# An attention and LUT-MLP layer on one core: low halves of the first two groups by a subtraction on TensorE and a copy on ScalarE, a smaller share of GpSimd, and new orders of work

## Chip, cores and metric

One core of a Trainium2 chip. The metric is the device time of one execution in microseconds, the median of several runs.

## What is computed

A block over 2048 tokens of width 256: layer norm, attention to 64 latent keys per head (16 heads, softmax over the 4 largest logits), a residual, then an MLP whose weights are looked up in a table of 16 values, and a second residual. `Wk` is not used.

```python
Q, V = (h @ Wq.T + bq), (h @ Wv.T + bv)          # h = layernorm(x), split into 16 heads of 16
attn_logits = einsum('bhtd,lhd->bhtl', Q, latent) / sqrt(16)
topk_logits, topk_idx = top_k(attn_logits, 4)
weighted = einsum('bhtk,bhtkd->bhtd', softmax(topk_logits), latent_h[..., topk_idx])
x = x + layernorm((weighted + V) @ Wo.T + bo)
gate, up = layernorm(x) @ lut[gate_idx].T, layernorm(x) @ lut[up_idx].T    # 688 wide
x = x + layernorm((silu(gate) * up) @ lut[down_idx].T)
```

## The kernel before

The tokens are worked on in eight groups of 256 (two tiles of 128). Each float32 operand of a product is split into a high half (fp32r) and a low half, and a product is three matmuls: high by high, high by low, low by high. For the activations `xT`, `q`, `attn` and `rT` ScalarE (ACT) copies the high half out of PSUM, and VectorE (DVE) then makes the low half from PSUM minus the high half. The MLP weights are made inside the kernel in nine pieces: DVE compares repeated indices with the table's positions (`one_hot`), TensorE (PE) multiplies by the values (`look_up`), and their high and low halves are taken by ACT, with PE's subtraction between (`weights_rest`). GpSimd (POOL) normalises, shifts and scales the logits' exponentials, masks them in tile 0 of each group, and makes the low halves of the hidden layer. Each engine runs one hand-written order in which several groups are in flight; semaphores join them.

Of the kernel before, what the change touches and what calls it, by code (L numbers as in the profile page):

```python
# [58 lines left out]
POOL_PICKS = {(0, 0), (1, 0), (2, 0), (3, 0), (4, 0), (5, 0), (6, 0), (7, 0)}  # L59


def build(nc, x_d, wq_d, bq_d, wv_d, bv_d, wo_d, bo_d, lb_d, lw_d, lut_d, idx_d, out_d):
    ctx = ExitStack()
    with ctx:
# [84 lines left out]
        X = ps("X", [P, KC, GT])  # L149
# [41 lines left out]
        s_xThi = sem("xT_hi")  # L191
        s_xTlo = sem("xT_lo")
        s_q = sem("q_in_psum")
        s_qhi = sem("q_hi")
        s_qlo = sem("q_lo")
# [15 lines left out]
        s_ahi = sem("attn_hi")  # L211
        s_alo = sem("attn_lo")
# [4 lines left out]
        s_rThi = sem("rT_hi")  # L217
        s_rTlo = sem("rT_lo")
# [50 lines left out]
        def _(sp):  # L269
# [26 lines left out]
            repeat_indices(2)  # L296
            sp.dma_start(lw[:, :, :], lw_d.rearrange("p (j n) -> p j n", j=J)).then_inc(s_lw, 16)
            sp.dma_start(w32[:, 2, :, :], wo_d.rearrange("(c p) n -> p c n", p=P)).then_inc(s_wo, 16)
            for r in (0, BO_LO):
                sp.dma_start(bo32[r:r + 1, :], bo_d.rearrange("(a n) -> a n", a=1)).then_inc(s_wo, 16)  # L300
            repeat_indices(3)
            load_x(2)
            repeat_indices(4)
            repeat_indices(5)
            load_x(3)
            repeat_indices(6)
            repeat_indices(7)
            repeat_indices(8)
# [6 lines left out]
        def _(pe):  # L315
# [25 lines left out]

            def q(g):
                pe.wait_ge(s_xTlo, g + 1)
                if g == 0:
                    pe.wait_ge(s_wlo["wq"], 1)
                if g == 1:
                    pe.wait_ge(s_lg, 2)
                after(pe, s_pTs, NT * (g - 2) + 2)
                for m in range(KC):
                    for c in range(KC):  # L350
                        last = split3(Q[:, m, :],
                                      [w[:, 0, c, m * P:(m + 1) * P] for w in (whi, wlo)],
                                      [w[:, g % 2, c, :] for w in (xThi, xTlo)], m == 0 and c == 0, c == KC - 1)
                last.then_inc(s_q, 1)

# [43 lines left out]

            def attn_out(g):  # L400
# [11 lines left out]
            def turn_residual(g):  # L412
                pe.wait_ge(s_rn, g + 1)
                turn(X, rn, s_rT)

# [69 lines left out]
            turn_x(1)  # L485
            weights_rest(0)
            look_up(1, 2)
            look_up(1, 3)
            look_up(2, 0)
            look_up(2, 1)  # L490
            look_up(2, 2)
            weights_rest(1)
            look_up(2, 3)
            q(1)
            look_up(3, 0)
            look_up(3, 1)
            weights_rest(2)
            logits(1, 0)
            look_up(3, 2)
            v(0)  # L500
            logits(1, 1)
            look_up(3, 3)
            look_up(4, 0)
            look_up(4, 1)
            weights_rest(3)
            look_up(4, 2)
            turn_probs(0, 0)
            look_up(4, 3)
            turn_probs(0, 1)
            weights_rest(4)  # L510
            look_up(5, 0)
            look_up(5, 1)
            look_up(5, 2)
            weigh(0)
            turn_x(2)
            look_up(5, 3)
            weights_rest(5)
            attn_out(0)
            q(2)
            look_up(6, 0)  # L520
            look_up(6, 1)
            look_up(6, 2)
            look_up(6, 3)
            logits(2, 0)
            logits(2, 1)
            turn_residual(0)
            weights_rest(6)
            gate_up(0, 0)
            look_up(7, 0)
            turn_probs(1, 0)  # L530
            v(1)
            gate_up(0, 1)
            turn_probs(1, 1)
            look_up(7, 1)
            look_up(7, 2)
            turn_x(3)
            weigh(1)
            gate_up(0, 2)
            look_up(7, 3)
            q(3)  # L540
            gate_up(0, 3)
            weights_rest(7)
            attn_out(1)
            logits(3, 0)
            logits(3, 1)
            gate_up(0, 4)
            look_up(8, 0)
            turn_probs(2, 0)
            look_up(8, 1)
            look_up(8, 2)  # L550
            turn_x(4)
            look_up(8, 3)
            turn_residual(1)
            turn_probs(2, 1)
            gate_up(0, 5)
            v(2)
            weigh(2)
            weights_rest(8)
            gate_up(1, 0)
            q(4)  # L560
            down(0, 0)
            gate_up(1, 1)
            down(0, 1)
            attn_out(2)
            down(0, 2)
            logits(4, 0)
            gate_up(1, 2)
            down(0, 3)
            gate_up(1, 3)
            logits(4, 1)  # L570
            turn_probs(3, 0)
            gate_up(1, 4)
            down(0, 4)
            turn_residual(2)
            down(0, 5)
            turn_x(5)
            turn_probs(3, 1)
            gate_up(1, 5)
            v(3)
            gate_up(2, 0)  # L580
            weigh(3)
            down(1, 0)
            gate_up(2, 1)
            attn_out(3)
            down(1, 1)
            q(5)
            gate_up(2, 2)
            down(1, 2)
            logits(5, 0)
            down(1, 3)  # L590
            gate_up(2, 3)
            down(1, 4)
            turn_probs(4, 0)
            down(1, 5)
            logits(5, 1)
            gate_up(2, 4)
            turn_residual(3)
            turn_probs(4, 1)
            gate_up(2, 5)
            v(4)  # L600
            turn_x(6)
            weigh(4)
            down(2, 0)
            gate_up(3, 0)
            q(6)
            down(2, 1)
            attn_out(4)
            gate_up(3, 1)
# [4 lines left out]
            down(2, 4)  # L613
            turn_probs(5, 0)
            down(2, 5)
            logits(6, 1)
            gate_up(3, 3)
            turn_residual(4)
            gate_up(3, 4)
            turn_probs(5, 1)  # L620
            v(5)
            gate_up(3, 5)
            weigh(5)
            turn_x(7)
            down(3, 0)
            gate_up(4, 0)
            q(7)
            gate_up(4, 1)
            attn_out(5)
            logits(7, 0)  # L630
            down(3, 1)
            gate_up(4, 2)
            down(3, 2)
            turn_probs(6, 0)
            gate_up(4, 3)
            logits(7, 1)
# [8 lines left out]
            gate_up(5, 0)  # L645
            weigh(6)
            gate_up(5, 1)
            down(4, 0)
            attn_out(6)
            down(4, 1)  # L650
            down(4, 2)
            gate_up(5, 2)
            down(4, 3)
            turn_probs(7, 0)
            down(4, 4)
            gate_up(5, 3)
            down(4, 5)
            turn_residual(6)
            turn_probs(7, 1)
            gate_up(5, 4)  # L660
            v(7)
            down(5, 0)
            gate_up(5, 5)
            weigh(7)
            gate_up(6, 0)
            down(5, 1)
            attn_out(7)
            down(5, 2)
            gate_up(6, 1)
            down(5, 3)  # L670
            down(5, 4)
            gate_up(6, 2)
            down(5, 5)
            gate_up(6, 3)
            turn_residual(7)
            gate_up(6, 4)
            down(6, 0)
            down(6, 1)
            gate_up(6, 5)
            down(6, 2)  # L680
            gate_up(7, 0)
            down(6, 3)
            gate_up(7, 1)
            down(6, 4)
# [13 lines left out]
        def _(act):  # L698
# [29 lines left out]

            def q_hi(g):
                act.wait_ge(s_q, g + 1)  # L730
                biased(qhi, Q, 0, s_qhi)

# [31 lines left out]
            def attn_hi(g):  # L764
                act.wait_ge(s_a, g + 1)
                biased(ahi, X, 1, s_ahi)

# [34 lines left out]
            def rT_hi(g):  # L802
                act.wait_ge(s_rT, g + 1)
                after(act, s_gu, NC * (g - 1))
                first_part(rThi[:, g % 2, :, :], X[:, :, :], s_rThi)

# [77 lines left out]
            wv_hi()  # L884
            ffn_weights_hi(0)
            xT_hi(1)
            logits(0, 1)
            ffn_weights_lo(0)
            ffn_weights_hi(1)
            centre_wo()  # L890
            top_exps(0, 0)
            wo_hi()
            q_hi(1)
            ffn_weights_lo(1)
            exps(0, 0)
            mean_x(2)
            squares_x(2)
            ffn_weights_hi(2)
            top_exps(0, 1)
            ffn_weights_lo(2)  # L900
            mean_x(3)
            squares_x(3)
            logits(1, 0)
            exps(0, 1)
            ffn_weights_hi(3)
            logits(1, 1)
            ffn_weights_lo(3)
            ffn_weights_hi(4)
            probs_turned(0, 0)
            probs_turned(0, 1)  # L910
            mean_x(4)
            top_exps(1, 0)
            attn_hi(0)
            ffn_weights_lo(4)
            ffn_weights_hi(5)
            exps(1, 0)
            xT_hi(2)
            squares_attn(0)
            ffn_weights_lo(5)
            top_exps(1, 1)  # L920
            q_hi(2)
            squares_residual(0)
            centre_down(6)
            logits(2, 0)
            ffn_weights_hi(6)
            rT_hi(0)
            exps(1, 1)
            ffn_weights_lo(6)
            tanh(0, 0)
            squares_x(4)  # L930
            mean_x(5)
            logits(2, 1)
            probs_turned(1, 0)
            tanh(0, 1)
            top_exps(2, 0)
            probs_turned(1, 1)
            h_hi(0, 0)
            xT_hi(3)
            exps(2, 0)
            attn_hi(1)  # L940
# [1058 lines left out]
```

## Time and profile before

| | us |
|---|---|
| median of 3 runs | 246.93 (245.06 to 248.8) |
| the profiled execution | 245.92 |
| its span in the trace | 244.1 |
| busy: PE | 217.1 (89%) |
| busy: DVE | 203.8 (83%) |
| busy: POOL | 193.3 (79%) |
| busy: ACT | 159.7 (65%) |
| chain that ended last: PE, POOL, DVE, ACT | 48%, 22%, 13%, 8% of the span |

```profile
## 2 busy tenths in 40 slices
PE   0599739989799989998999999999999998999991
DVE  4689999999999989998999899889999955446451
ACT  2248873686677868987587765768648627654541
POOL 6766929478999899799989999989898895275441
PEclk9999977999799999999999999999999999999997
```

Each digit is a fortieth of the span (6.1 us), in tenths of it busy; PEclk is TensorE's granted clock in tenths of full speed. Times in a chain are those of the work followed back from the last instruction to what released it.

### The profile page before, as it was taken

To read this page: it belongs to the slowest core of one execution; us is meant where nothing else is said; L and a number is where in the kernel's file an instruction comes from. 1 tells how busy PE (TensorE), PEld (TensorE's weight loads), DVE (VectorE), ACT (ScalarE), POOL (GpSimd) and SP (SyncE) were. 2 spreads that over 40 slices of the span, in tenths; PEclk is the share of its full clock that TensorE was granted. 3 is DMA by queue.
4 is the path that set the end of the run, shared out by engine and by line. 5 is a ranking of instruction groups with operands and counts; after the bars stand their busy time and mean duration, and the time that the engine had idled before them with its cause. 6 is when DMAs were issued, how large, how long until landed. Compare 5 with 4: busy or idle time off the path is not lost.

```text
span 244.1 us, 6242 instructions
## 1 busy us (share of the span) xinstructions
PE 217.1 (89%) x2057; PEld 185.1 (76%) x2057; DVE 203.8 (83%) x1059; ACT 159.7 (65%) x421; POOL 193.3 (79%) x226
## 2 busy tenths in 40 slices
PE   0599739989799989998999999999999998999991
PEld 0454426655587948998899989989999988899990
DVE  4689999999999989998999899889999955446451
ACT  2248873686677868987587765768648627654541
POOL 6766929478999899799989999989898895275441
PEclk9999977999799999999999999999999999999997
DMA  6985563413000000000100010010001001001011
GB/s 153 228 222 133 105 164 101 87 24 68 0 4 0 3 0 5 0 0 4 43 3 0 3 46 1 4 43 3 1 3 43 1 4 43 3 0 43 3 43 43
DMA packets 8099, 10.23 MB, mean 42 GB/s; under 512 B 1282, under 2 KB 7044, under 8 KB 8068
## 3 DMA queue, kind: packets, MB, share of 16 engines
q1 hardware_dynamic: 7540, 8.73, 12.9%
q0 software_dynamic: 528, 1.11, 3.3%
q8 instruction: 16, 0.26, 0.5%
q14 instruction: 15, 0.12, 0.2%
HBM read 5.52 MB, written 2.10 MB: 31 GB/s over the span
## 4 chain that ended last, share of the span: by engine, by line
PE 48%; POOL 22%; DVE 13%; ACT 8%; issue 4%; DMA 2%; SPq 1%; POOLq 0%; DVEq 0%; ACTq 0%
PE GU L319 6%; PE GU L321 5%; PE GU L320 5%; POOL rn L1678 5%; POOL pr L1718 5%; POOL pr L1713 4%; DVE hot L1257 3%; DVE m L1204 3%; PE LP L376 3%; PE GU L462 3%; PE X L396 3%; PE LP L367 3%; PE Y L462 2%; DMA pT<-lb_in 2%; PE X L319 2%
## 5 line engine op out<-in xcount | busy, mean ns | idle before, releaser
L319 PE MATMUL GU<-rThi,fhi 128*128 128x256 f32 x176 | 52.0, 295 | 2.0 <-DVE rTlo L1137 1.1
L321 PE MATMUL GU<-rThi,flo 128*128 128x256 f32 x176 | 50.0, 284 | 0.0
L320 PE MATMUL GU<-rTlo,fhi 128*128 128x256 f32 x176 | 49.9, 284 | 0.0
L1725 POOL TENSOR_TENSOR hlo<-gates,hhi 128x256 fp32r<-128x256 f32 (+1 forms) x48 | 35.1, 736 | 11.7 <-ACT hhi L704 11.5
L1204 DVE MAX8 m<-lg 128x8 f32<-128x68 f32 x256 | 37.3, 214 | 0.5 <-ACT lg L739 0.5
L319 PEld LDWEIGHTS GU<-rThi,fhi 128*128 128x128 f32 x176 | 33.5, 191 | 4.8 <-DVE gates L1247 1.9
L1718 POOL TENSOR_TENSOR pr<-pr,r 128x1024 f32<-128x1024 f32 x16 | 31.2, 1948 | 3.5 <-DVE r L1227 3.4
L321 PEld LDWEIGHTS GU<-rThi,flo 128*128 128x128 f32 x176 | 33.6, 191 | 0.0
L320 PEld LDWEIGHTS GU<-rTlo,fhi 128*128 128x128 f32 x176 | 33.6, 191 | 0.0
L1257 DVE TENSOR_SCALAR hot<-rep,sought 128x2048 bf16<-128x2048 bf16 (+1 forms) x36 | 28.8, 831 | 1.4 <-DMA rep<-rep 1.4
L810 ACT ACTIVATE gates<-GU 128x256 f32<-128x256 f32 (+1 forms) x48 | 18.0, 378 | 17.0 <-PE GU L321 16.9
L1239 DVE SCALAR_TENSOR_TENSOR gates<-gates,GU 128x256 f32<-128x256 f32 (+1 forms) x48 | 19.7, 411 | 11.1 <-ACT gates L810 11.0
L1216 DVE MATCH_REPLACE8 marked<-m,lg 128x64 f32<-128x64 f32 x128 | 25.2, 208 | 0.0
L1216 DVE MATCH_REPLACE8 marked<-e,lg 128x64 f32<-128x64 f32 x128 | 25.2, 207 | 0.0
L1247 DVE TENSOR_TENSOR gates<-gates,GU 128x256 f32<-128x256 f32 (+1 forms) x48 | 19.9, 415 | 6.1 <-POOL hlo L1725 5.3
L704 ACT ACTIVATE hhi<-gates 128x256 fp32r<-128x256 f32 (+1 forms) x48 | 19.6, 416 | 7.2 <-DVE gates L1247 7.0
L739 ACT ACTIVATE lg<-LP 128x1024 f32<-128x1024 f32 x16 | 16.4, 1026 | 10.9 <-PE LP L367 10.8
L319 PE MATMUL Y<-fhi,hhi 128*128 128x256 f32 x80 | 23.3, 291 | 0.0
L320 PE MATMUL Y<-flo,hhi 128*128 128x256 f32 x80 | 22.6, 282 | 0.0
L321 PE MATMUL Y<-fhi,hlo 128*128 128x256 f32 x80 | 22.4, 281 | 0.0
L1713 POOL TENSOR_TENSOR pr<-pr,marked 128x1024 f32<-128x1024 f32 x8 | 19.2, 2395 | 0.6 <-DVE marked L1216 0.4
L462 PE MATMUL Y<-hot,pick 128*32 128x512 bf16 (+1 forms) x288 | 17.9, 381 | 1.4 <-ACT flo L711 1.4
(144 smaller groups left out, 675.6 us busy)
## 6 DMA issues: line engine op xcount, KB each, us to landing
rep<-rep SPq DMA_DIRECT2D x24, 128.0 KB, 2.5
out<-rep SPq DMA_DIRECT2D x8, 256.0 KB, 2.1
rep<-idx_in POOLq DMA_DIRECT2D x8, 128.0 KB, 3.8
x<-x_in SPq DMA_DIRECT2D x1, 1024.0 KB, 8.0
x<-x_in SPq DMA_DIRECT2D x2, 256.0 KB, 3.8
x<-x_in SPq DMA_DIRECT2D x1, 512.0 KB, 4.8
pT<-wq_in SPq DMA_DIRECT2D x1, 256.0 KB, 3.9
pT<-lb_in SPq DMA_DIRECT2D x1, 256.0 KB, 5.6
```

Source lines behind the costliest of these rows:

```text
L319: pe.matmul(out, lh, rh, start=first, stop=False, skip_group_check=True)
L320: pe.matmul(out, lh, rl, start=False, stop=False, skip_group_check=True)
L321: return pe.matmul(out, ll, rh, start=False, stop=last, skip_group_check=True)
L462: last = pe.matmul(bank_of(i)[b * RB:(b + 1) * RB, 0:w], pick[:, s, p, :], hot[:, s, b, 0:w], start=s == 0 and p == 0, stop=s == STEPS - 1 ...
L1204: last = dve.max(m8[t][:, h, :], lg[t][:, h, :])
L1216: last = dve.match_replace(marked[t][:, h, :], values[t][:, h, :], lg[t][:, h, 0:L], mark)
L1239: dve.scalar_tensor_tensor(ga[0:rows, f % 2, :], th[0:rows, f % 2, :], 1.0, GU[f % 2][0:rows, 0, :], ALU.add, ALU.mult).then_inc(s_ga, 1)
L1247: dve.tensor_tensor(h32[0:rows, f % 2, :], ga[0:rows, f % 2, :], GU[f % 2][at:at + rows, u, :], ALU.mult).then_inc(s_h, 1)
L1257: dve.tensor_scalar(hot[:, s, :, 0:w], rep[:, i % SLOTS, :, 0:w], sought[:, s:s + 1], None, ALU.is_equal)\
L1713: pool.tensor_tensor(pr[t][:, :, :], pr[t][:, :, :], marked[t][:, :, :], ALU.mult).then_inc(s_pr[t], 1)
L1718: pool.tensor_tensor(pr[t][:, :, :], pr[t][:, :, :], r4[t][:, :].rearrange("p (h a) -> p h a", a=1).broadcast_to([P, H, L]), ALU.mult)\
L1725: pool.tensor_tensor(hlo[0:rows, f, :], h32[0:rows, f % 2, :], hhi[0:rows, f, :].bitcast(F32), ALU.subtract).then_inc(s_hlo, 1)
```

## The change

1. In groups 0 and 1 the low halves of `xT`, `q`, `attn` and `rT` are made another way: PE takes the high half off in PSUM with a matmul by the negative identity, and ACT copies what is left. Groups 2 to 7 keep DVE's subtraction.
2. POOL masks the exponentials of tile 0 in groups 0 to 3 only; in groups 4 to 7 DVE does it, and so marks the places of the top four in the form that this needs.
3. The orders on all engines are new: in the first part the attention of groups 0 and 1 stands earlier relative to the look-ups of the MLP weights, and SyncE repeats the indices of piece 1 ahead of the second load of `x`.

```diff
-POOL_PICKS = {(0, 0), (1, 0), (2, 0), (3, 0), (4, 0), (5, 0), (6, 0), (7, 0)}
+POOL_PICKS = {(0, 0), (1, 0), (2, 0), (3, 0)}
...
             repeat_indices(0)
+            repeat_indices(1)
             load_x(1)
-            repeat_indices(1)
+            repeat_indices(2)
...
+            def x_rest(g):
+                if g == 0:
+                    pe.wait_ge(s_neg, 1)
+                pe.wait_ge(s_xThi, g + 1)
+                take_off(XT[:, :, :], xThi[:, g % 2, :, :], s_xTng)
...
             turn_x(0)
+            x_rest(0)
             q(0)
             look_up(0, 0)
+            q_rest(0)
             look_up(0, 1)
             look_up(0, 2)
+            logits(0, 0)
             look_up(0, 3)
-            logits(0, 0)
             logits(0, 1)
...
+            def xT_lo(g):
+                act.wait_ge(s_xTng, g + 1)
+                first_part(xTlo[:, g % 2, :, :], XT, s_xTlo)
...
             wq_hi()
+            xT_hi(0)
+            xT_lo(0)
             blocks_hi()
-            xT_hi(0)
+            q_hi(0)
             mean_x(1)
+            q_lo(0)
             squares_x(1)
-            q_hi(0)
...
             lut_parts()
-            xT_lo(0)
+            negative_identity()
             one_hot(0, 0)
...
-            negative_identity()
-            q_lo(0)
...
             top(0, 0, 2)
-            one_hot(2, 0)
-            one_hot(2, 1)
-            one_hot(2, 2)
             top(0, 0, 3)
-            one_hot(2, 3)
             top(0, 1, 0)
             top(0, 1, 1)
-            xT_lo(1)
             top(0, 1, 2)
+            sums(0, 0)
+            reciprocals(0, 0)
             top(0, 1, 3)
-            one_hot(3, 0)
...
```

## Rows read from the trace of the kernel before

**Rows 1.** Busy time by window: us, PE, PEld, DVE, ACT, POOL, clock, DMA share, GB/s.
```profile
0.00:20.00 20.00, 10.92 (x112) 6.92 (x112) 13.61 (x52) 7.71 (x18) 13.48 (x29) 1.00 0.82 200
20.00:40.00 20.00, 13.90 (x154) 7.73 (x147) 20.00 (x105) 15.62 (x43) 13.66 (x12) 0.83 0.59 137
40.00:60.00 20.00, 18.55 (x253) 12.15 (x253) 19.86 (x94) 12.54 (x33) 14.70 (x17) 1.00 0.28 55
...
140.00:160.00 20.00, 20.00 (x184) 18.73 (x183) 18.51 (x113) 13.22 (x37) 19.45 (x21) 1.00 0.05 16
```

**Rows 2.** Costliest groups by line and shape, the whole span.
```profile
L1140 DVE SCALAR_TENSOR_TENSOR qlo<-LP,bqv,qhi 128x256 fp32r<-128x256 f32 x16 | 7.0, 476 | 0.9 <-ACT qhi L721 0.9
L1137 DVE TENSOR_TENSOR xTlo<-LP,xThi 128x512 fp32r<-128x512 f32 x8 | 5.5, 685 | 0.9 <-ACT xThi L704 0.8
L333 PE MATMUL Y<-fhi,neg 128*128 128x512 f32 x5 | 2.4, 478 | 0.0
```

**Rows 3.** The same view, POOL's masking; DVE's form of it follows.
```profile
L1713 POOL TENSOR_TENSOR pr<-pr,marked 128x1024 f32<-128x1024 f32 x8 | 19.2, 2395 | 0.6 <-DVE marked L1216 0.4
...
L1232 DVE SCALAR_TENSOR_TENSOR pr<-marked,pr 128x1024 f32<-128x1024 f32 x8 | 10.1, 1265 | 0.3
```

More of the change, by code:

```diff
@@ L485, in _ @@
             turn_x(1)
+            look_up(1, 2)
+            x_rest(1)
             weights_rest(0)
-            look_up(1, 2)
+            q(1)
+            v(0)
             look_up(1, 3)
+            q_rest(1)
+            logits(1, 0)
             look_up(2, 0)
             look_up(2, 1)
+            turn_probs(0, 0)
+            logits(1, 1)
+            weights_rest(1)
             look_up(2, 2)
-            weights_rest(1)
             look_up(2, 3)
-            q(1)
+            turn_probs(0, 1)
@@ L495, in _ @@
+            weights_rest(2)
             look_up(3, 0)
+            weigh(0)
             look_up(3, 1)
-            weights_rest(2)
-            logits(1, 0)
+            attn_rest(0)
+            turn_x(2)
             look_up(3, 2)
-            v(0)
-            logits(1, 1)
             look_up(3, 3)
+            attn_out(0)
+            q(2)
+            weights_rest(3)
             look_up(4, 0)
             look_up(4, 1)
-            weights_rest(3)
+            logits(2, 0)
+            logits(2, 1)
@@ L506, in _ @@
             look_up(4, 2)
-            turn_probs(0, 0)
+            turn_residual(0)
+            turn_probs(1, 0)
+            residual_rest(0)
             look_up(4, 3)
-            turn_probs(0, 1)
-            weights_rest(4)
[L511 to L515, printed above, removed]
+            look_up(5, 0)
+            gate_up(0, 0)
+            look_up(5, 1)
+            turn_probs(1, 1)
+            look_up(5, 2)
+            weights_rest(4)
@@ L516, in _ @@
             look_up(5, 3)
+            v(1)
             weights_rest(5)
-            attn_out(0)
-            q(2)
+            weigh(1)
             look_up(6, 0)
+            turn_x(3)
             look_up(6, 1)
+            attn_rest(1)
             look_up(6, 2)
             look_up(6, 3)
-            logits(2, 0)
-            logits(2, 1)
-            turn_residual(0)
+            attn_out(1)
+            gate_up(0, 1)
             weights_rest(6)
-            gate_up(0, 0)
+            gate_up(0, 2)
@@ L546, in _ @@
             gate_up(0, 4)
+            turn_probs(2, 0)
             look_up(8, 0)
-            turn_probs(2, 0)
+            residual_rest(1)
             look_up(8, 1)
+            turn_probs(2, 1)
+            turn_x(4)
+            v(2)
+            gate_up(0, 5)
+            weigh(2)
             look_up(8, 2)
-            turn_x(4)
+            gate_up(1, 0)
             look_up(8, 3)
[L553 to L556, printed above, removed]
@@ L557, in _ @@
-            weigh(2)
+            q(4)
+            attn_out(2)
             weights_rest(8)
-            gate_up(1, 0)
-            q(4)
+            gate_up(1, 1)
             down(0, 0)
-            gate_up(1, 1)
+            gate_up(1, 2)
             down(0, 1)
-            attn_out(2)
+            logits(4, 0)
             down(0, 2)
-            logits(4, 0)
-            gate_up(1, 2)
+            logits(4, 1)
             down(0, 3)
+            turn_probs(3, 0)
+            down(0, 4)
@@ L569, in _ @@
+            down(0, 5)
+            turn_residual(2)
             gate_up(1, 3)
-            logits(4, 1)
-            turn_probs(3, 0)
+            turn_probs(3, 1)
+            v(3)
             gate_up(1, 4)
-            down(0, 4)
-            turn_residual(2)
-            down(0, 5)
+            weigh(3)
             turn_x(5)
-            turn_probs(3, 1)
+            down(1, 0)
             gate_up(1, 5)
-            v(3)
+            down(1, 1)
+            attn_out(3)
+            q(5)
@@ L580, in _ @@
+            down(1, 2)
             gate_up(2, 0)
-            weigh(3)
-            down(1, 0)
+            down(1, 3)
             gate_up(2, 1)
-            attn_out(3)
-            down(1, 1)
-            q(5)
+            logits(5, 0)
+            down(1, 4)
             gate_up(2, 2)
[L588 to L593, printed above, removed]
             down(1, 5)
             logits(5, 1)
+            gate_up(2, 3)
@@ L613, in _ @@
             down(2, 4)
+            logits(6, 1)
+            down(2, 5)
             turn_probs(5, 0)
-            down(2, 5)
-            logits(6, 1)
             gate_up(3, 3)
             turn_residual(4)
+            turn_probs(5, 1)
             gate_up(3, 4)
-            turn_probs(5, 1)
             v(5)
+            turn_x(7)
+            weigh(5)
             gate_up(3, 5)
-            weigh(5)
-            turn_x(7)
             down(3, 0)
@@ L632, in _ @@
             gate_up(4, 2)
+            logits(7, 1)
+            turn_probs(6, 0)
             down(3, 2)
-            turn_probs(6, 0)
             gate_up(4, 3)
-            logits(7, 1)
             down(3, 3)
@@ L653, in _ @@
             down(4, 3)
+            gate_up(5, 3)
+            down(4, 4)
+            down(4, 5)
+            gate_up(5, 4)
+            turn_residual(6)
             turn_probs(7, 0)
[L655 to L658, printed above, removed]
+            gate_up(5, 5)
+            down(5, 0)
+            down(5, 1)
+            gate_up(6, 0)
             turn_probs(7, 1)
-            gate_up(5, 4)
             v(7)
-            down(5, 0)
-            gate_up(5, 5)
+            down(5, 2)
             weigh(7)
[L665 to L669, printed above, removed]
             down(5, 3)
             down(5, 4)
+            down(5, 5)
+            attn_out(7)
+            gate_up(6, 1)
             gate_up(6, 2)
-            down(5, 5)
+            down(6, 0)
             gate_up(6, 3)
+            down(6, 1)
+            gate_up(6, 4)
             turn_residual(7)
-            gate_up(6, 4)
-            down(6, 0)
-            down(6, 1)
             gate_up(6, 5)
             down(6, 2)
+            down(6, 3)
             gate_up(7, 0)
-            down(6, 3)
+            down(6, 4)
             gate_up(7, 1)
-            down(6, 4)
             down(6, 5)
@@ L877, in _ @@
             wq_hi()
+            xT_hi(0)
+            xT_lo(0)
             blocks_hi()
-            xT_hi(0)
+            q_hi(0)
             mean_x(1)
+            q_lo(0)
             squares_x(1)
-            q_hi(0)
             logits(0, 0)
             wv_hi()
+            logits(0, 1)
+            xT_hi(1)
+            top_exps(0, 0)
             ffn_weights_hi(0)
-            xT_hi(1)
-            logits(0, 1)
+            xT_lo(1)
             ffn_weights_lo(0)
+            exps(0, 0)
@@ L889, in _ @@
+            centre_wo()
+            top_exps(0, 1)
+            mean_x(2)
+            q_hi(1)
+            exps(0, 1)
+            q_lo(1)
+            logits(1, 0)
+            squares_x(2)
             ffn_weights_hi(1)
-            centre_wo()
-            top_exps(0, 0)
             wo_hi()
-            q_hi(1)
+            logits(1, 1)
+            probs_turned(0, 0)
+            ffn_weights_hi(2)
             ffn_weights_lo(1)
-            exps(0, 0)
-            mean_x(2)
-            squares_x(2)
@@ L916, in _ @@
-            exps(1, 0)
-            xT_hi(2)
+            probs_turned(0, 1)
+            mean_x(3)
+            top_exps(1, 0)
+            ffn_weights_lo(2)
+            attn_hi(0)
+            exps(1, 0)
+            attn_lo(0)
+            xT_hi(2)
+            top_exps(1, 1)
+            ffn_weights_hi(3)
+            squares_x(3)
             squares_attn(0)
-            ffn_weights_lo(5)
-            top_exps(1, 1)
+            exps(1, 1)
             q_hi(2)
             squares_residual(0)
+            mean_x(4)
@@ L923, in _ @@
+            logits(2, 0)
+            ffn_weights_lo(3)
+            rT_hi(0)
+            rT_lo(0)
+            probs_turned(1, 0)
+            logits(2, 1)
+            tanh(0, 0)
+            ffn_weights_hi(4)
+            probs_turned(1, 1)
+            ffn_weights_hi(5)
+            squares_x(4)
+            top_exps(2, 0)
+            ffn_weights_lo(4)
+            ffn_weights_lo(5)
+            attn_hi(1)
+            exps(2, 0)
+            attn_lo(1)
             centre_down(6)
-            logits(2, 0)
+            h_hi(0, 0)
@@ L925, in _ @@
             ffn_weights_hi(6)
-            rT_hi(0)
-            exps(1, 1)
+            squares_attn(1)
+            xT_hi(3)
             ffn_weights_lo(6)
-            tanh(0, 0)
-            squares_x(4)
+            tanh(0, 1)
+            top_exps(2, 1)
             mean_x(5)
[L932 to L940, printed above, removed]
@@ L941, in _ @@
-            top_exps(2, 1)
+            squares_residual(1)
+            q_hi(3)
             centre_down(7)
+            ffn_weights_hi(7)
             tanh(0, 2)
-            ffn_weights_hi(7)
-            q_hi(3)
+            exps(2, 1)
+            h_hi(0, 1)
+            logits(3, 0)
+            rT_hi(1)
             ffn_weights_lo(7)
-            exps(2, 1)
-            squares_attn(1)
-            logits(3, 0)
-            squares_x(5)
-            tanh(0, 3)
-            h_hi(0, 1)
-            squares_residual(1)
@@ L954, in _ @@
-            probs_turned(2, 0)
-            tanh(0, 4)
             h_hi(0, 2)
             logits(3, 1)
-            rT_hi(1)
+            probs_turned(2, 0)
+            tanh(0, 3)
+            rT_lo(1)
+            tanh(0, 4)
+            probs_turned(2, 1)
+            top_exps(3, 0)
             h_hi(0, 3)
-            probs_turned(2, 1)
+            squares_x(5)
+            h_hi(0, 4)
             tanh(0, 5)
+            xT_hi(4)
+            exps(3, 0)
+            attn_hi(2)
+            tanh(1, 0)
@@ L979, in _ @@
+            tanh(1, 1)
+            q_hi(4)
+            exps(3, 1)
             h_hi(1, 0)
             tanh(1, 2)
-            exps(3, 1)
-            h_hi(1, 1)
-            mean_x(7)
-            squares_residual(2)
-            tanh(1, 3)
-            probs_turned(3, 0)
-            logits(4, 1)
+            mean_x(6)
+            logits(4, 0)
+            squares_residual(2)
+            logits(4, 1)
+            squares_x(6)
+            squares_down(0)
+            rT_hi(2)
+            probs_turned(3, 0)
@@ L988, in _ @@
+            tanh(1, 3)
+            top_exps(4, 0)
+            mean_x(7)
+            probs_turned(3, 1)
+            h_hi(1, 1)
+            h_hi(1, 2)
+            attn_hi(3)
             tanh(1, 4)
-            h_hi(1, 2)
-            rT_hi(2)
-            squares_down(0)
-            top_exps(4, 0)
+            exps(4, 0)
             h_hi(1, 3)
+            tanh(1, 5)
+            xT_hi(5)
+            exps(4, 1)
+            top_exps(4, 1)
+            squares_attn(3)
+            q_hi(5)
@@ L1023, in _ @@
-            tanh(2, 5)
+            h_hi(2, 4)
             xT_hi(6)
-            h_hi(2, 4)
-            top_exps(5, 1)
-            exps(5, 0)
             attn_hi(4)
             h_hi(2, 5)
+            top_exps(5, 1)
             tanh(3, 0)
-            exps(5, 1)
             q_hi(6)
-            squares_attn(4)
-            logits(6, 0)
             tanh(3, 1)
             h_hi(3, 0)
+            squares_attn(4)
+            exps(5, 1)
+            logits(6, 0)
             squares_residual(4)
-            h_hi(3, 1)
@@ L1059, in _ @@
             h_hi(3, 5)
+            squares_attn(5)
             tanh(4, 1)
-            squares_attn(5)
+            h_hi(4, 0)
             logits(7, 0)
+            exps(6, 1)
             squares_residual(5)
-            h_hi(4, 0)
+            tanh(4, 2)
+            probs_turned(6, 0)
+            logits(7, 1)
+            tanh(4, 3)
             h_hi(4, 1)
-            tanh(4, 2)
-            logits(7, 1)
             h_hi(4, 2)
-            tanh(4, 3)
             tanh(4, 4)
-            probs_turned(6, 0)
             top_exps(7, 0)
@@ L1383, in _ @@
-            mark(1, 1, 0)
-            top(2, 0, 0)
-            reciprocals(1, 1)
-            top(2, 0, 1)
-            rT_lo(0)
-            mark(1, 1, 1)
-            top(2, 0, 2)
-            mark(1, 1, 2)
-            top(2, 0, 3)
-            mark(1, 1, 3)
+            mark(1, 0, 2)
+            mark(1, 0, 3)
+            xT_lo(2)
+            sums(1, 1)
+            one_hot(4, 0)
+            mark(1, 1, 0)
+            one_hot(4, 1)
+            add_attn(0)
+            q_lo(2)
+            mark(1, 1, 1)
@@ new lines, in _ @@
+            reciprocals(1, 1)
+            mark(1, 1, 2)
+            one_hot(4, 2)
+            one_hot(4, 3)
+            mark(1, 1, 3)
+            top(2, 0, 0)
+            top(2, 0, 1)
+            one_hot(5, 0)
+            one_hot(5, 1)
+            one_hot(5, 2)
+            probs(1, 1)
+            one_hot(5, 3)
+            top(2, 0, 2)
+            top(2, 0, 3)
+            one_hot(6, 0)
+            one_hot(6, 1)
+            gate(0, 0)
+            one_hot(6, 2)
+            top(2, 1, 0)
@@ L1393, in _ @@
+            sums(2, 0)
+            top(2, 1, 1)
+            top(2, 1, 2)
+            hidden(0, 0)
+            reciprocals(2, 0)
+            one_hot(6, 3)
+            mark(2, 0, 0)
+            mark(2, 0, 1)
+            top(2, 1, 3)
+            one_hot(7, 0)
             one_hot(7, 1)
             one_hot(7, 2)
-            probs(1, 1)
-            top(2, 1, 0)
-            top(2, 1, 1)
-            top(2, 1, 2)
-            top(2, 1, 3)
-            gate(0, 0)
-            mark(2, 0, 0)
@@ L1414, in _ @@
+            reciprocals(2, 1)
+            mark(2, 1, 1)
             gate(0, 2)
-            q_lo(3)
-            sums(2, 1)
             hidden(0, 2)
-            reciprocals(2, 1)
-            mark(2, 1, 0)
-            one_hot(8, 1)
-            mark(2, 1, 1)
+            mark(2, 1, 2)
+            mark(2, 1, 3)
+            top(3, 0, 0)
+            top(3, 0, 1)
+            top(3, 0, 2)
+            probs(2, 1)
             one_hot(8, 2)
-            add_attn(1)
-            top(3, 0, 0)
@@ L1444, in _ @@
-            mark(3, 0, 0)
-            gate(1, 0)
+            top(3, 1, 0)
+            gate(0, 4)
+            hidden(0, 3)
+            hidden(0, 4)
+            sums(3, 0)
+            top(3, 1, 1)
+            reciprocals(3, 0)
+            top(3, 1, 2)
+            top(3, 1, 3)
+            one_hot(8, 3)
+            mark(3, 0, 0)
+            xT_lo(4)
+            attn_lo(2)
+            sums(3, 1)
+            gate(0, 5)
             hidden(0, 5)
             mark(3, 0, 1)
-            attn_lo(2)
@@ L1457, in _ @@
             gate(1, 1)
-            hidden(1, 1)
-            reciprocals(3, 1)
-            top(4, 0, 0)
-            mark(3, 1, 2)
-            add_attn(2)
-            top(4, 0, 1)
-            gate(1, 2)
-            hidden(1, 2)
+            q_lo(4)
+            mark(3, 1, 2)
+            reciprocals(3, 1)
+            gate(1, 2)
+            add_attn(2)
+            mark(3, 1, 3)
+            top(4, 0, 0)
+            top(4, 0, 1)
+            hidden(1, 1)
             top(4, 0, 2)
-            mark(3, 1, 3)
             probs(3, 1)
             top(4, 0, 3)
-            gate(1, 3)
-            hidden(1, 3)
             top(4, 1, 0)
-            gate(1, 4)
-            hidden(1, 4)
+            top(4, 1, 1)
             rT_lo(2)
             add_down(0)
-            top(4, 1, 1)
+            gate(1, 3)
+            hidden(1, 2)
             top(4, 1, 2)
+            mark(4, 0, 0)
             top(4, 1, 3)
+            sums(4, 0)
+            mark(4, 0, 1)
+            mark(4, 0, 2)
+            hidden(1, 3)
+            mark(4, 0, 3)
+            attn_lo(3)
+            gate(1, 4)
+            mark(4, 1, 0)
+            xT_lo(5)
+            reciprocals(4, 0)
+            mark(4, 1, 1)
+            mark(4, 1, 2)
+            hidden(1, 4)
             gate(1, 5)
             hidden(1, 5)
-            mark(4, 0, 0)
-            sums(4, 0)
+            q_lo(5)
+            add_attn(3)
+            sums(4, 1)
             gate(2, 0)
-            reciprocals(4, 0)
-            mark(4, 0, 1)
-            attn_lo(3)
-            xT_lo(5)
+            reciprocals(4, 1)
+            probs(4, 0)
             hidden(2, 0)
-            mark(4, 0, 2)
-            mark(4, 0, 3)
-            sums(4, 1)
-            mark(4, 1, 0)
-            add_attn(3)
-            q_lo(5)
             gate(2, 1)
+            mark(4, 1, 3)
             hidden(2, 1)
-            mark(4, 1, 1)
-            gate(2, 2)
-            reciprocals(4, 1)
             top(5, 0, 0)
@@ L1503, in _ @@
             top(5, 0, 2)
-            mark(4, 1, 2)
+            probs(4, 1)
+            gate(2, 2)
+            top(5, 0, 3)
             hidden(2, 2)
-            top(5, 0, 3)
-            mark(4, 1, 3)
-            probs(4, 1)
+            add_down(1)
+            mark(5, 0, 0)
+            sums(5, 0)
             gate(2, 3)
+            rT_lo(3)
+            mark(5, 0, 1)
             top(5, 1, 0)
+            top(5, 1, 1)
+            top(5, 1, 2)
             hidden(2, 3)
-            rT_lo(3)
-            add_down(1)
-            top(5, 1, 1)
             gate(2, 4)
-            sums(5, 0)
-            top(5, 1, 2)
+            top(5, 1, 3)
+            reciprocals(5, 0)
+            mark(5, 0, 2)
+            hidden(2, 4)
+            mark(5, 0, 3)
+            mark(5, 1, 0)
+            xT_lo(6)
             gate(2, 5)
-            reciprocals(5, 0)
-            hidden(2, 4)
-            top(5, 1, 3)
             hidden(2, 5)
-            xT_lo(6)
-            mark(5, 0, 0)
-            mark(5, 0, 1)
+            mark(5, 1, 1)
+            attn_lo(4)
+            mark(5, 1, 2)
+            gate(3, 0)
             sums(5, 1)
-            attn_lo(4)
-            mark(5, 0, 2)
-            gate(3, 0)
-            mark(5, 0, 3)
+            hidden(3, 0)
+            q_lo(6)
             reciprocals(5, 1)
-            mark(5, 1, 0)
-            q_lo(6)
-            hidden(3, 0)
-            mark(5, 1, 1)
-            mark(5, 1, 2)
+            probs(5, 0)
+            gate(3, 1)
+            mark(5, 1, 3)
             add_attn(4)
-            gate(3, 1)
             top(6, 0, 0)
+            hidden(3, 1)
             top(6, 0, 1)
-            mark(5, 1, 3)
-            hidden(3, 1)
             top(6, 0, 2)
+            top(6, 0, 3)
+            gate(3, 2)
             probs(5, 1)
-            gate(3, 2)
             hidden(3, 2)
             add_down(2)
-            top(6, 0, 3)
+            mark(6, 0, 0)
             rT_lo(4)
+            gate(3, 3)
             top(6, 1, 0)
+            sums(6, 0)
+            hidden(3, 3)
             top(6, 1, 1)
-            gate(3, 3)
+            top(6, 1, 2)
+            top(6, 1, 3)
             gate(3, 4)
-            hidden(3, 3)
-            top(6, 1, 2)
-            sums(6, 0)
-            top(6, 1, 3)
-            reciprocals(6, 0)
-            mark(6, 0, 0)
             hidden(3, 4)
@@ L1606, in _ @@
             attn_lo(6)
-            reciprocals(7, 1)
-            mark(7, 0, 3)
-            hidden(5, 0)
-            mark(7, 1, 0)
-            mark(7, 1, 1)
-            gate(5, 1)
-            mark(7, 1, 2)
-            add_attn(6)
-            hidden(5, 1)
-            gate(5, 2)
-            mark(7, 1, 3)
-            probs(7, 1)
-            hidden(5, 2)
-            rT_lo(6)
-            add_down(4)
-            gate(5, 3)
-            gate(5, 4)
-            hidden(5, 3)
-            hidden(5, 4)
+            mark(7, 0, 3)
+            mark(7, 1, 0)
+            hidden(5, 0)
+            gate(5, 1)
+            sums(7, 1)
+            mark(7, 1, 1)
+            mark(7, 1, 2)
+            hidden(5, 1)
+            add_attn(6)
+            gate(5, 2)
+            hidden(5, 2)
+            mark(7, 1, 3)
+            reciprocals(7, 1)
+            gate(5, 3)
+            probs(7, 0)
+            hidden(5, 3)
+            add_down(4)
+            gate(5, 4)
+            rT_lo(6)
+            hidden(5, 4)
+            probs(7, 1)
             gate(5, 5)
@@ L1641, in _ @@
             hidden(6, 4)
+            rT_lo(7)
             gate(6, 5)
```

449 lines of the change are left out of this document (197 added, 252 removed).

## The prediction

> From about 80 us on TensorE is the bound: in the stretch from 140 to 160 us it is busy all of 20.00 us [rows 1]. Relief of DVE or POOL there buys almost nothing. Time can be won in the first 60 us, where TensorE is busy 43.4 us and idle 16.6; between 20 and 60 us DVE works without a pause (39.86 of 40), and TensorE's clock falls to 0.83 in the stretch from 20 to 40 us [rows 1].
>
> The change takes from DVE, in exactly this part, the low halves of two groups: four operations of 685 ns and eight of 476 ns (those of the attention and the residual are alike), together 6.5 us [rows 2]. It adds to TensorE eight subtractions of 478 ns, 3.8 us [rows 2], and as many copies to ACT, which was busy 28.2 of the same 40 us [rows 1]. POOL loses four maskings of 2395 ns, 9.6 us; DVE gains four of 1265 ns, 5.1 us, where it has 1.5 us free in 20 [rows 1, 3]. Beside a full TensorE this neither wins nor costs much.
>
> So the sum: TensorE has 3.8 us more work; its idle time at the start should shrink by nearly DVE's 6.5 us, since the look-ups and the logits are fed earlier and the low half of q no longer stands behind one-hots on DVE; the denser start may give back about 0.5 us of slow clock. That makes 3.8 - 6.5 - 0.5 = -3.2 us, from 246.9 to 243.7 us.
>
> The strongest way to the other side: the chain through ACT is longer than that through DVE (copy, subtraction, copy), ACT's queue delays it further, and the early gaps stay, while TensorE pays its 3.8 us and DVE's added 5.1 us opens gaps in groups 4 to 7; then it ends at 252.5 us.
>
> Predicted: 243.7 us, range 239.5 to 248.3; faster by over 2% 0.30, within 2% 0.61, slower by over 2% 0.09.

## The result and the profile after

| | before | after |
|---|---|---|
| median | 246.51 us (4 runs) | 254.17 us (4 runs, 252.97 to 254.56) |
| ratio | | 1.032, 95% interval 1.026 to 1.039 |
| span of the profiled execution | 244.1 us | 252.8 us |
| PE busy / idle in the span | 217.1 / 27.0 us | 222.4 / 30.4 us |
| DVE busy | 203.8 us | 211.6 us |
| POOL busy | 193.3 us | 181.9 us |

The change makes the kernel slower by 7.7 us. Of the 8.7 us by which the span grows, 5.3 are more busy time of TensorE (PE) and 3.4 more idle time. The medians below leave out two executions that stand far from the others of their kernels, one of 713.8 us and one of 307.9 us, in which TensorE's granted clock read 0.65 from 14.5 us on.

Busy time by window of the kernel after, which answers to [rows 1] (us, PE, PEld, DVE, ACT, POOL, clock, DMA share, GB/s):

```profile
0.00:20.00 20.00, 9.12 (x54) 5.04 (x54) 10.36 (x42) 7.28 (x18) 10.80 (x27) 1.00 0.91 197
20.00:40.00 20.00, 17.31 (x175) 10.75 (x169) 17.88 (x102) 15.23 (x37) 13.64 (x13) 0.91 0.39 87
40.00:60.00 20.00, 13.72 (x136) 8.52 (x133) 19.94 (x91) 11.97 (x28) 13.69 (x13) 0.83 0.32 81
...
140.00:160.00 20.00, 19.55 (x174) 18.17 (x173) 19.20 (x116) 13.06 (x30) 17.09 (x22) 1.00 0.05 15
```

PE is idle 19.9 us in the first 60 us, where it was idle 16.6. The stretch from 20 to 40 us is better filled, that from 40 to 60 us has lost 4.8 us of work, and the slow clock has moved there. The late window is full in both kernels.

Groups by line and shape of the kernel after; they answer to [rows 2] and [rows 3], with three groups added that show where the time went:

```profile
L1194 DVE SCALAR_TENSOR_TENSOR qlo<-LP,bqv,qhi 128x256 fp32r<-128x256 f32 x12 | 5.2, 477 | 0.4 <-ACT qhi L751 0.4
L1191 DVE TENSOR_TENSOR xTlo<-LP,xThi 128x512 fp32r<-128x512 f32 x6 | 4.1, 684 | 0.3 <-ACT xThi L734 0.2
L337 PE MATMUL LP<-qhi,neg 128*128 128x512 f32 x2 | 1.3, 650 | 1.3 <-ACT qhi L751 1.3
L337 PE MATMUL LP<-xThi,neg 128*128 128x512 f32 x2 | 1.3, 628 | 1.7 <-ACT xThi L734 1.7
L337 PE MATMUL X<-ahi,neg 128*128 128x512 f32 x2 | 1.0, 502 | 0.4 <-ACT ahi L751 0.4
L337 PE MATMUL X<-rThi,neg 128*128 128x512 f32 x2 | 1.0, 496 | 0.0
L1763 POOL TENSOR_TENSOR pr<-pr,marked 128x1024 f32<-128x1024 f32 x4 | 9.9, 2483 | 0.9 <-DVE marked L1270 0.8
L1286 DVE SCALAR_TENSOR_TENSOR pr<-marked,pr 128x1024 f32<-128x1024 f32 x12 | 15.7, 1310 | 0.5 <-POOL pr L1768 0.4
...
L1311 DVE TENSOR_SCALAR hot<-rep,sought 128x2048 bf16<-128x2048 bf16 x32 | 34.7, 1115 | 8.3 <-DMA rep<-rep 4.8 <-PE GU L484 3.2 <-PE Y L484 0.3
L1311 DVE TENSOR_SCALAR hot<-rep,sought 128x1024 bf16<-128x1024 bf16 x4 | 2.6, 680 | 0.0
L1194 DVE SCALAR_TENSOR_TENSOR bo<-bo,nm_o,bohi 1x256 fp32r<-1x256 f32 x1 | 2.9, 2922 | 0.0
```

The eight subtractions cost TensorE 4.6 us. The surprise is in the last three lines. The same one-hots took 27.1 us in the kernel before, as its own row shows, and one row of 256 elements, the low half of the output bias, took 0.47:

```profile
L1257 DVE TENSOR_SCALAR hot<-rep,sought 128x2048 bf16<-128x2048 bf16 x32 | 27.1, 875 | 1.4 <-DMA rep<-rep 1.4
```

Take the mean of all 36 one-hots (831 ns before, 1067 ns after) times 36, and add that row: the same work takes 30.4 us of DVE before and 41.3 us after. (The records of neighbours overlap a little, so these sums lie about 1 us above the busy times.) That is 10.9 us more, where the change took 6.5 us away.

### The profile page after: what moved, and what is told of

Same layout as the page of the kernel before. It is cut to its first block, busy times and chain, and to the rows that moved or that the text cites. A ratio compares the mean times of both kernels' runs of the same rounds, so it can differ in the third digit from the quotient of the medians.

```text
span 252.8 us, 6256 instructions
## 1 busy us (share of the span) xinstructions
PE 222.4 (88%) x2065; PEld 186.8 (74%) x2065; DVE 211.6 (84%) x1051; ACT 166.1 (66%) x433; POOL 181.9 (72%) x222
## 4 chain that ended last, share of the span: by engine, by line
PE 54%; DVE 21%; POOL 10%; ACT 4%; DMA 4%; issue 4%; SPq 0%; POOLq 0%; DVEq 0%; ACTq 0%
DVE marked L1270 6%; PE GU L323 6%; PE GU L325 6%; PE GU L324 6%; DVE hot L1311 5%; PE LP L390 4%; PE Y L484 4%; DVE m L1258 4%; POOL rn L1728 3%; PE X L410 3%; PE Y L323 3%; PE GU L484 2%; PE Y L324 2%; PE Y L325 2%; DMA rep<-idx_in 2%
## 5 line engine op out<-in xcount | busy, mean ns | idle before, releaser
L323 PE MATMUL GU<-rThi,fhi 128*128 128x256 f32 x176 | 51.2, 291 | 1.9 <-DVE gates L1301 1.8
L1775 POOL TENSOR_TENSOR hlo<-gates,hhi 128x256 fp32r<-128x256 f32 (+1 forms) x48 | 35.8, 751 | 16.2 <-ACT hhi L734 15.7
L1311 DVE TENSOR_SCALAR hot<-rep,sought 128x2048 bf16<-128x2048 bf16 (+1 forms) x36 | 37.3, 1067 | 8.3 <-DMA rep<-rep 4.8
L1768 POOL TENSOR_TENSOR pr<-pr,r 128x1024 f32<-128x1024 f32 x16 | 30.5, 1908 | 11.8 <-DVE r L1281 7.3
L1270 DVE MATCH_REPLACE8 marked<-m,lg 128x64 f32<-128x64 f32 x192 | 37.8, 209 | 0.0
L1258 DVE MAX8 m<-lg 128x8 f32<-128x68 f32 x256 | 36.3, 212 | 0.0
L1748 POOL TENSOR_TENSOR pr<-lg,m 128x1024 f32<-128x1024 f32 x12 | 23.7, 1975 | 0.0
L390 PE MATMUL LP<-ident,pr 128*128 128x128 f32 x128 | 18.3, 289 | 5.6 <-DVE pr L1286 5.6
L390 PEld LDWEIGHTS LP<-ident,pr 128*128 128x128 f32 x128 | 15.4, 150 | 7.7 <-DVE pr L1286 6.5
```

What stands on the lines that cost most here:

```text
L323: pe.matmul(out, lh, rh, start=first, stop=False, skip_group_check=True)
L390: last = pe.transpose(LP[t][:, j * P:(j + 1) * P], pr[t][:, 2 * j:2 * j + 2, :].rearrange("p h l -> p (h l)"), ident[:, :])
L1258: last = dve.max(m8[t][:, h, :], lg[t][:, h, :])
L1270: last = dve.match_replace(marked[t][:, h, :], values[t][:, h, :], lg[t][:, h, 0:L], mark)
L1311: dve.tensor_scalar(hot[:, s, :, 0:w], rep[:, i % SLOTS, :, 0:w], sought[:, s:s + 1], None, ALU.is_equal)\
L1748: pool.tensor_tensor(dst, lg[t][:, :, 0:L], m8[t][:, :, K_TOP:K_TOP + 1].broadcast_to([P, H, L]), ALU.subtract)\
```

## What held DVE

The timeline of the kernel after (start, duration in us), first DVE without its many short searches, then POOL, then PE around its longest gap:

```profile
31.10 2.32 DVE L1311 TENSOR_SCALAR hot<-rep,sought 128x2048 bf16<-128x2048 bf16 x1
...
42.51 0.87 DVE L1194 SCALAR_TENSOR_TENSOR wlo<-pT,nm_o,whi 128x256 fp32r<-128x256 f32 x2
43.41 2.92 DVE L1194 SCALAR_TENSOR_TENSOR bo<-bo,nm_o,bohi 1x256 fp32r<-1x256 f32 x1
46.36 1.47 DVE L1286 SCALAR_TENSOR_TENSOR pr<-marked,pr 128x1024 f32<-128x1024 f32 x1
...
73.83 2.10 DVE L1311 TENSOR_SCALAR hot<-rep,sought 128x2048 bf16<-128x2048 bf16 x1
```

```profile
30.97 1.90 POOL L1768 TENSOR_TENSOR pr<-pr,r 128x1024 f32<-128x1024 f32 x1
...
43.48 0.41 POOL L1756 TENSOR_TENSOR e<-m 128x128 f32<-128x128 f32 x1
43.84 1.93 POOL L1748 TENSOR_TENSOR lg<-lg,m 128x1024 f32<-128x1024 f32 x1
...
73.00 2.38 POOL L1748 TENSOR_TENSOR lg<-lg,m 128x1024 f32<-128x1024 f32 x1
```

```profile
40.78 1.48 PE L484 MATMUL GU<-hot,pick 128*32 128x512 bf16 x24
47.89 1.97 PE L390 MATMUL LP<-ident,pr 128*128 128x128 f32 x8 [5.62 <-DVE pr L1286]
```

Add start and duration. POOL's operations end at 32.87, 45.77 and 75.38 us; DVE's end at 33.42, 46.33 and 75.93, each time 0.55 to 0.56 us later. A one-hot of full width that meets nothing takes 0.74 to 0.75 us. So DVE's operation does not run slowly: the rows fit one that waits until POOL's has ended, and then runs. This text calls that a hold. The Trainium skill, page "SBUF — State Buffer", section "SBUF: two separate sides", says that DVE and GpSimd share one pair of SBUF ports as an exclusive lock, for DVE operations in a two-port mode, or with two inputs from SBUF when the GpSimd operation reads SBUF too; the one that starts first has it, and "the other fully blocks". The ends above agree. Which of the two started first the rows do not always settle: the held row's record begins 0.07 us ahead of POOL's.

The masking of tile 1 of group 0 stands behind the held row. It ends at 47.83 us, and PE, whose next work is to turn those probabilities, is idle for 5.62 us.

## Experiments

Ratios are to the kernel before, run on the same chip beside each; 95% intervals in brackets.

### The subtraction alone

```diff
 (orders and GpSimd share of the kernel before, but negative_identity() ahead of the first one-hot on DVE)
+x_rest / q_rest / attn_rest / residual_rest for g = 0, 1    (PE)
+xT_lo / q_lo / attn_lo / rT_lo for g = 0, 1                 (ACT)
-xT_lo / q_lo / attn_lo / rT_lo for g = 0, 1                 (DVE)
```

> The kernel before, with its own orders and its own share of GpSimd, and only the low halves of groups 0 and 1 moved to a subtraction on TensorE and a copy on ScalarE. Theory A (the new orders cost the time: they bring the one-hots of DVE under the 1024-wide operations of POOL, and a one-hot that meets one is held until it ends): this part alone gives TensorE about 4 us and takes 6.5 us from DVE, so the time stays within 2 us of the kernel before, 244.5 to 248.5 us. Theory B (the subtractions themselves, and the longer chain copy, subtraction, copy, are the loss): at least 4 us slower, 250.5 to 254 us.

Measured: 249.35 us, ratio 1.012 [1.008, 1.016], 3.0 us over the 246.36 us of the kernel before. That lies between the two theories, nearer to A. The one-hots keep their length:

```profile
L1311 DVE TENSOR_SCALAR hot<-rep,sought 128x2048 bf16<-128x2048 bf16 (+1 forms) x36 | 28.9, 829 | 8.1 <-DMA rep<-rep 5.0
```

In the old orders DVE's relief becomes idle time, not speed: 8.1 us ahead of the one-hots where it was 1.4, 5.0 of them until indices landed. PE waits 3.2 us once at the start for ACT's first copy of `xT`, which stands in ACT's order behind a copy that waits for a load:

```profile
PE LP L337 <- ACT xThi L734: 3.7, 2, 3.2
```

PE is idle 17.8 us in the first 60 us, where it was idle 16.6. The part costs something by itself, but it does not lengthen one-hots.

### GpSimd's smaller share alone

```diff
-POOL_PICKS = {(0, 0), ..., (7, 0)}
+POOL_PICKS = {(0, 0), (1, 0), (2, 0), (3, 0)}
 (orders before; probs(4..7, 0) moved from POOL's to DVE's order)
```

> The kernel before, with its own orders and DVE's low halves, and only the masking of tile 0 of groups 4 to 7 moved from POOL to DVE. Theories A and B both expect no difference over 1.5 us (245 to 248 us), since TensorE is busy nearly all of the stretch where these stand. Theory C (DVE's four added operations of 1.27 us are the loss): 3 to 5 us slower, 249.5 to 251.5 us.

Measured: 248.72 us (three executions, 248.63 to 249.6), ratio 1.010 [1.006, 1.014]. No theory named this size: 2.4 us, smaller than C's. It is clear of noise by its interval, but three of the 13 executions of the kernel before beside it also took 248.6 to 249.0 us, so the size is loose. From 100 us on, PE is busy 136.3 us of the last 144 in the kernel before and 137.1 of the last 147 here, so about 2 us of it is idle time in the later groups.

The trace shows where DVE's maskings hurt. Each of the four meets a scaling of POOL, which then takes 2.69 to 2.89 us instead of 1.91, together 3.5 us more; one of them:

```profile
150.03 1.38 DVE L1232 SCALAR_TENSOR_TENSOR pr<-marked,pr 128x1024 f32<-128x1024 f32 x1
```

```profile
150.28 2.88 POOL L1722 TENSOR_TENSOR pr<-pr,r 128x1024 f32<-128x1024 f32 x1
```

In the kernel after, the scalings of these groups take 1.90 to 1.91 us: its orders keep them apart from the maskings. That these holds are the 2.4 us was not tried.

### The new orders with DVE's low halves

```diff
 (kernel after)
-x_rest ... residual_rest (PE), xT_lo ... rT_lo (ACT) for g = 0, 1
+xT_lo, q_lo, attn_lo, rT_lo for g = 0, 1 in DVE's order
```

> The kernel after, with its orders and its share of GpSimd, but the low halves of groups 0 and 1 made by DVE as before (each put into DVE's order where its high half is due). Theory A: the loss stays, 251 to 257 us, since DVE keeps its holds under POOL and gets 6.5 us of work back. Theory B: the loss goes with the subtractions, 245 to 248.5 us.

Measured: 257.33 us, ratio 1.043 [1.038, 1.048]: slower still. One-hots stay long, and the same gap of PE is 6.9 us:

```profile
L1295 DVE TENSOR_SCALAR hot<-rep,sought 128x2048 bf16<-128x2048 bf16 (+1 forms) x36 | 38.8, 1111 | 2.1 <-DMA rep<-rep 1.4
```

```profile
PE LP L390 <- DVE pr L1270: 7.7, 2, 6.9
```

Theory B falls. The holds on the one-hots come with the new orders, since neither of the other two parts alone lengthened them (829 and 830 ns on average), and in these orders the subtraction gains about 3 us (257.3 against 254.2), where in the old ones it loses 3.

### The held row left out

```diff
 (kernel after)
-                dve.wait_ge(s_whi, N_BO)
-                biased_low(bo2[BO_LO:BO_LO + 1, :], ...).then_inc(s_wlo["wo"], 1)
```

The low half of the output bias is left out of the result.

> The kernel after without one operation of DVE, the low half of the output bias (one row of 256; that low half is left out of the result). In the trace after it took 2.92 us (before: 0.47), from 43.41 to 46.33 us, while POOL ran two wide operations, and the masking behind it on DVE ended TensorE's longest gap of 5.62 us. Theory A: the gap shrinks by some 2.5 to 2.9 us, part of the slow clock behind it goes too, and as the gap is carried to the end the time falls by 2.5 to 4 us, to 250.2 to 251.7 us. Its rival (early gaps are made good later, since the later stages are bound by something else): under 0.7 us less, 253.5 us or more.

Measured: 248.70 us, ratio 1.007 [1.003, 1.012], so 5.5 us under the kernel after, for one operation that needs 0.47 us. PE's wait fell from 5.6 to 2.4 us:

```profile
PE LP L390 <- DVE pr L1287: 2.4, 1, 2.4
```

The direction is A's, but the gain is larger than it gave; the one-hots are a little shorter too, 1034 ns on average where they took 1067. That left open whether the hold or the place of this operation was the point.

### POOL waits for that row

```diff
 (kernel after, POOL's order)
+            pool.wait_ge(s_wlo["wo"], 2)
             shift(1, 0)
```

> The kernel after with one wait added: POOL starts the wide shift of the logits of group 1, tile 0 (1.93 us, at 43.84 us in the trace after) only when DVE has made the low half of the output bias. No work is taken out. Theory A (the one-row operation is held by POOL's wide operation, and this hold is most of what the new orders lose): the operation takes 0.47 to 0.7 us instead of 2.92, TensorE's gap of 5.62 us falls to 2.8 to 3.3 us, and the time falls by 3.5 to 5.5 us, to 248.7 to 250.7 us. Its rival (the operation itself or what stands in DVE's order is the loss, and leaving the operation out gained by that): the time stays at 253 us or more.

Measured: 254.16 us, ratio 1.033 [1.026, 1.041]: no gain at all, though the row took 0.78 us and PE's gap 3.3 us. Theory A's number is missed. The timelines of DVE and POOL show why:

```profile
42.32 0.78 DVE L1194 SCALAR_TENSOR_TENSOR bo<-bo,nm_o,bohi 1x256 fp32r<-1x256 f32 x1
43.13 1.23 DVE L1286 SCALAR_TENSOR_TENSOR pr<-marked,pr 128x1024 f32<-128x1024 f32 x1
44.27 2.43 DVE L1311 TENSOR_SCALAR hot<-rep,sought 128x2048 bf16<-128x2048 bf16 x1
...
58.03 2.75 DVE L1311 TENSOR_SCALAR hot<-rep,sought 128x2048 bf16<-128x2048 bf16 x1
```

```profile
43.18 2.97 POOL L1748 TENSOR_TENSOR lg<-lg,m 128x1024 f32<-128x1024 f32 x1 [0.37 <-DVE bo L1194]
```

POOL's shift, begun beside DVE's masking of two SBUF tiles, took 2.97 us instead of 1.93, and the next one-hot ended 0.55 us behind it (46.70 after 46.15). The hold was handed on, not removed: one-hots and row sum to 42.4 us here, against 41.3 in the kernel after. That suggests that the sum of the holds counts, which the next two runs test.

### POOL lets DVE go first, eight places

```diff
 (kernel after, POOL's order; each wait stands ahead of the operation named)
+wait_ge(s_hot, 4)  blocks_lo()        +wait_ge(s_hot, 10) scale_exps(0, 0)
+wait_ge(s_hot, 12) probs(0, 0)        +wait_ge(s_wlo["wo"], 2) shift(1, 0)
+wait_ge(s_hot, 16) shift(1, 1)        +wait_ge(s_hot, 27) shift(2, 0)
+wait_ge(s_hot, 33) shift(2, 1)        +wait_ge(s_hot, 34) probs(2, 0)
```

> The kernel after with eight waits added on POOL, each ahead of a wide operation that in the trace after ran into an operation of DVE which was held (the low half of the latent blocks with the memsets behind it, the scaling and the masking of group 0, the two shifts of group 1, the two shifts and the masking of group 2): POOL starts it when the one-hot or the bias row has been made. No work is taken out. Theory A (holds under POOL are the loss of the new orders): DVE's one-hots sum to 26 to 31 us instead of 38.4, the last of them ends 5 to 9 us earlier than at 105.1 us, and the time falls to 243.5 to 248 us. Rival (the one row alone was critical, the other holds fall into slack or only shift the wait to POOL): no more than 1.5 us below the kernel with the one wait, 247.5 to 251 us.

Measured: 244.7 us (nine executions, 243.63 to 245.31), ratio 0.994 [0.992, 0.997], 9.5 us under the kernel after with the same work. There is no trace of one of these nine, so the sum of the one-hots that was expected stays unchecked.

### The first five of these waits

```diff
 (kernel after, POOL's order: the waits of blocks_lo, scale_exps(0, 0), probs(0, 0), shift(1, 0), shift(1, 1))
```

> The kernel after with five of the eight waits: those of the first 55 us (the low half of the latent blocks with its memsets, the scaling and the masking of group 0, the two shifts of group 1). No work is taken out. Theory A (the sum of the holds in the stretch in which DVE feeds TensorE is the loss; the kernel with one wait only handed its hold to the next one-hots): no one-hot before 55 us is held over 1.3 us, the one-hots and the bias row sum to 34 to 37 us instead of 41.3, TensorE is idle 13.5 to 16.5 us in the first 60 us instead of 19.9, and the time is 245 to 248.5 us. Rival (the holds are no loss; the kernel with eight waits is faster through its other order in groups 1 and 2, or only through the three later waits): 251 us or more, or a shorter time without the holds having gone.

Measured: 245.86 us (245.09 to 246.48), ratio 0.995 [0.991, 0.999]: 8.3 us under the kernel after. Its groups and windows:

```profile
L1311 DVE TENSOR_SCALAR hot<-rep,sought 128x2048 bf16<-128x2048 bf16 x32 | 30.7, 994 | 5.3 <-DMA rep<-rep 3.2 <-PE GU L484 1.8 <-PE Y L484 0.3
```

```profile
0.00:20.00 20.00, 11.41 (x98) 6.76 (x102) 11.32 (x47) 8.98 (x21) 12.92 (x30) 1.00 0.92 210
20.00:40.00 20.00, 17.29 (x165) 10.53 (x158) 19.55 (x123) 15.86 (x38) 17.58 (x15) 0.83 0.37 82
40.00:60.00 20.00, 16.06 (x199) 10.34 (x197) 20.00 (x108) 15.41 (x41) 16.40 (x16) 1.00 0.26 73
60.00:80.00 20.00, 20.00 (x242) 14.39 (x238) 19.51 (x77) 15.41 (x44) 13.49 (x16) 1.00 0.14 28
```

One-hots and the row now sum to 35.1 us (41.3 in the kernel after), PE is idle 15.2 us in the first 60 us instead of 19.9, and the long gap is gone. One expectation is missed: two one-hots before 55 us are still held, for totals of 1.96 and 2.43 us. Some of the gain at the start may be the landing of the first indices, which let the first one-hot begin at 11.2 us here and at 12.7 us in the profile after. In the kernel with the old low halves and new orders it began at 10.9 us and that one was the slowest of all, so this alone does not set the time.

Put the five kernels with the new orders side by side, by the sum of one-hots and row: 35.1 us goes with 245.9, 37.2 (the row left out) with 248.7, 41.3 with 254.2, 42.4 (one wait) with 254.2, and 42.9 (DVE's low halves) with 257.3.

## Why the prediction was wrong

The forecast was 243.7 us, with 239.5 to 248.3 as its range; the kernel took 254.2, against 246.5 before.

**The main cause.** The new orders bring DVE's one-hots, and one small operation, under the wide operations of POOL, where they are held: three whose rows were read end 0.55 to 0.56 us behind the end of POOL's operation, whatever time they began. The 36 one-hots and the low half of the output bias, one row of 256, took 30.4 us of DVE before and 41.3 us after. When POOL was only told to wait at five places in the first 55 us until DVE had made the one-hots or the row due there, with all the work kept, the time fell from 254.2 to 245.9 us. That is 8.3 us, more than the whole loss of 7.7 us. The share of the new orders was not measured by itself: no run has them with GpSimd's old share.

**That TensorE is the bound in the later part and time is won or lost in the first 60 us: right in the main.** From 100 us on it is nearly always busy in both kernels, and what it loses before is carried to the end. Between the kernel after and the one with the five waits the spans differ by 9.2 us: 4.6 us of TensorE's idle time in the first 60 us, 2.0 us in the next 20, and 2.6 us of its busy time, which no run explains in full.

**DVE's 6.5 us as TensorE's gain: the step that failed.** The prediction said that TensorE's idle time in the first 60 us would shrink by nearly the 6.5 us that DVE was relieved of. It took the durations of DVE's operations as fixed and only counted which ones go. The idle time grew by 3.3 us instead, from 16.6 to 19.9. Even in the old orders, with only the subtractions moved, it grew to 17.8 us, and the kernel took 249.4 us, 3.0 us more than before: one-hots kept their mean (829 ns against 831), and DVE was idle 8.1 us ahead of them where it had been idle 1.4. In the new orders the duration of the one-hots itself rose to a mean of 1067 ns.

**The price of the subtractions: near.** 3.8 us of TensorE were forecast, 4.6 us measured, since the four on `xT` and `q` took 628 to 650 ns and not 478. The prediction counted as many copies on ACT, eight; there are twelve, 5.8 us, and it gave them no price. That this part is the loss was in the prediction's rival, and it is refuted as the main one: with DVE's low halves put back in the new orders the kernel took 257.3 us, 3 us more than with the subtraction.

**The slow clock, 0.5 us to be given back: not seen.** TensorE's mean granted clock over the first 60 us is 0.94 before and 0.91 after, and over the whole span 0.973 and 0.976. In and behind the gap of 5.6 us, from 46 to about 52 us, it reads 0.50, the lower level of 1.2 GHz.

**GpSimd's smaller share, called neutral: mis-sized.** With four maskings moved from POOL to DVE and nothing else, the kernel was 2.4 us slower (ratio 1.010, 1.006 to 1.014), about 2 us of it as idle time of TensorE in the later groups. The prediction read 20.00 of 20 us busy in one window as room for delays. It priced DVE's four maskings by their own 1.3 us only; in that run each of them met a scaling of POOL, which took 2.69 to 2.89 us instead of 1.91. In the changed kernel, whose orders differ, these scalings keep their 1.9 us.

**The prediction's own way to a slower kernel: near in time by luck, wrong in the main reason.** It named 252.5 us, without a sum, through a longer chain on ACT and gaps in groups 4 to 7. The time came within 2 us, but in the changed kernel PE's waits for ACT's copies in the first 40 us are 0.7 to 1.7 us each, and the longest gap behind the start, 5.62 us, waits for DVE.

The parts do not add up: subtraction alone +3.0 us and share alone +2.4 us in the old orders, orders and share together +11.0 us, all three +7.7 us.

## What to carry to other kernels

Where DVE and POOL work side by side, an order decides which of their operations meet, and a meeting can cost about the whole length of the other's operation: here one-hots of 0.75 us took 2.1 to 2.8 us, and a row of 0.47 us took 2.9. Before an order is judged by counted durations, compare the mean of the same group in both traces, and check whether long ones end a fixed time behind an operation of the other engine. A wait that lets the short producer go first can pay for itself, but one wait alone may only hand the hold on: one wait, at the longest hold, gave nothing, five such waits gave 8.3 us.

## What the runs showed of the hardware

- A held DVE operation ended 0.55 to 0.56 us behind POOL's in the three cases shown, all from the changed kernel. The held operation need not be large: one row of 256 float32 took 2.92 us, and 0.47 where it met nothing.
- Not every operation of POOL holds one-hots: beside its normalisation (`rn`, two operations from 64.17 us for 2.21 us) two one-hots took 1.41 us together, their free time.
- Other operations of DVE were not stretched like this: the maximum searches (`m<-lg`) took 214 ns before and 212 ns after on average, the replacements 207 to 209 ns in both.
- The hold goes both ways: POOL's shift of 1.93 us took 2.97 us when it began beside DVE's masking with two inputs from SBUF, and four of its scalings of 1.91 us took 2.69 to 2.89.
